# Nine dummy products ahead of the transposes of the first quad's shift

**Profiler page.** One profiled execution on the slowest core, in us unless ns is written; L12 is line 12 of the kernel. 1 busy time (PEld: TensorE's weight loads), 2 busy tenths in 40 slices (PEclk: granted clock), 3 DMA queues, 4 the chain that ended last, 5 costly groups with the idle time before them and its releaser, 6 DMA issues.

```text
span 234.2 us, 3794 instructions; the slowest of 8 cores (230.9 to 234.2 us)
## 1 busy us (share of the span) xinstructions
PE 208.1 (89%) x1400; PEld 146.9 (63%) x1400; DVE 165.5 (71%) x386; ACT 113.0 (48%) x185; POOL 73.5 (31%) x104
## 2 busy tenths in 40 slices
PE   8549899869999999999697778769898999999995
PEld 3347779659899969879677323524343444444894
DVE  4938969987632857878898879878889887604312
ACT  6136609035361861871675631515565567853210
POOL 3440129106979434513765162105000000001000
PEclk9955999797679999999999999976999999999999
DMA  5999970000000000009009053092000000000001
GB/s 110 282 241 320 345 273 8 0 3 1 3 0 3 0 0 3 0 19 163 0 0 179 4 109 71 7 289 77 0 0 3 1 3 1 4 0 0 3 0 45
DMA packets 19298, 15.04 MB, mean 64 GB/s; under 512 B 13200, under 2 KB 16720, under 8 KB 19280
## 3 DMA queue, kind: packets, MB, share of 16 engines
q1 hardware_dynamic: 19280, 14.80, 24.5%
HBM read 11.38 MB, written 0.26 MB: 50 GB/s over the span
## 4 chain that ended last, share of the span: by engine, by line
PE 38%; issue 25%; DVE 16%; DMA 9%; POOL 7%; SPq 2%; ACT 2%; POOLq 0%; DVEq 0%; ACTq 0%
PE P L1577 9%; PE P L1606 5%; PE P L1589 5%; DMA s_buf<-in_L_cond_w_w 4%; DMA pos_i<-in_pos 3%; PE P L1507 3%; PE P L1538 2%; PE P L1523 2%; PE P L1878 2%; DMA work<-s_buf 2%; POOL s_buf L671 2%; PE P L1529 2%; PE P L1561 1%; POOL s_buf L606 1%; DVE s_buf L843 1%
## 5 line engine op out<-in xcount | busy, mean ns | idle before, releaser
L1162 DVE TENSOR_REDUCE pmax<-P 128x1 f32<-128x512 f32 x64 | 42.0, 687 | 8.2 <-PE P L1725 8.0
L1481 ACT ACTIVATE s_buf<-P 128x1024 f32<-128x1024 f32 x32 | 32.8, 1024 | 17.4 <-PE P L1766 17.0
L1725 PE MATMUL P<-work,q_st 96*128 96x512 bf16 x64 | 25.0, 415 | 2.7 <-DVE pmax L1162 1.2
L562 POOL TENSOR_TENSOR nrm<-nrm,minus_half 128x2 f32<-128x2 f32 x13 | 10.2, 788 | 54.1 <-DVE nrm L760 53.4
L1517 PE MATMUL P<-ones_bf 128*128 128x512 bf16 x79 | 22.5, 412 | 2.1 <-DVE ones_bf L850 1.1
L1766 PE MATMUL P<-q_st,work 98*128 98x256 bf16 x128 | 20.5, 285 | 0.0
L1778 PE MATMUL P<-s_buf,v_all 128*32 128x256 f32 x256 | 20.2, 391 | 0.1
L1589 PE MATMUL P<-w_hi,h_hi 128*128 128x256 f32 x64 | 19.1, 298 | 0.0
L1589 PE MATMUL P<-w_lo,h_hi 128*128 128x256 f32 x64 | 18.1, 283 | 0.0
L1589 PE MATMUL P<-w_hi,h_lo 128*128 128x256 f32 x64 | 18.1, 283 | 0.0
L1354 ACT ACTIVATE s_buf<-P,small 128x256 f32<-128x256 f32 x32 | 13.4, 470 | 9.5 <-PE P L1577 7.5
(11 more groups left out here) (227 smaller groups left out, 452.9 us busy)
## 6 DMA issues: line engine op xcount, KB each, us to landing
v_all<-in_L_cond_W SPq DMA_DIRECT2D x2, 1024.0 KB, 17.6
work<-in_L_cond_adaln_w SPq DMA_DIRECT2D x1, 1536.0 KB, 22.8
s_buf<-in_L_cond_w_w SPq DMA_DIRECT2D x2, 704.0 KB, 7.7
x_tok<-in_x SPq DMA_DIRECT2D x1, 768.0 KB, 11.8
work<-in_L_cond_Wm SPq DMA_DIRECT2D x1, 768.0 KB, 15.4
w_qkv<-in_L_cond_qkv_w SPq DMA_DIRECT2D x1, 768.0 KB, 11.8
s_buf<-in_L_cond_w_w SPq DMA_DIRECT2D x1, 640.0 KB, 9.4
work<-in_L_cond_Wm SPq DMA_DIRECT2D x1, 512.0 KB, 6.7
```

Of the source, the lines that this page charges most:

```text
L1162: v.tensor_reduce(out=pmax[:, m, hd, t, half:half + 1], in_=bank, axis=AX.X, op=ALU.max).then_inc(bank_used, 1)
L1481: a.activation(probs[:, b % (PV_LAG + 1), :], (P01, P23)[b % 2][:, :], ACT.Exp).then_inc(p_ready, 1)
L1725: return mm(bank, q_st[0:SP_ROWS, h, t * P:(t + 1) * P], k_st[0:SP_ROWS, h, half * BANK:(half + 1) * BANK], start=True, stop=True)
```

**Starting point.**

| what | value |
|---|---|
| time, median of 3 runs | 237.55 us (236.18 to 246.11) |
| the profiled execution's own time | 235.99 us |
| its span (slowest core, core 0) | 234.2 us |
| spans of cores 0 to 3 | 234.2, 232.6, 233.8, 233.2 us |
| their mean granted TensorE clock | 0.934, 0.941, 0.927, 0.941 |
| spans of cores 4 to 7 | 230.9, 232.3, 232.5, 231.5 us |
| their mean granted TensorE clock | 0.948, 0.949, 0.934, 0.948 |
| busy on core 0, share of the span | PE 89%, DVE 71%, ACT 48%, POOL 31% |
| dummy products (line 1517) on core 0 | 79, 22.5 us busy |
| row maxima (line 1162) on core 0 | 64, 687 ns each |

**Task.**

```python
x_mod = _rms(x) * (1.0 + scale_msa[:, None, :]) + shift_msa[:, None, :]
q, k, v = jnp.split(x_mod @ qkv_w, 3, axis=-1)      # 16 heads of 16
q = _rms(q, lnq_w)
k = _rms(k, lnk_w)
q, k = _rope(q, k, pos)
scores = jnp.einsum('bhqd,bhkd->bhqk', q, k) / jnp.sqrt(jnp.float32(Dh))
attn = jax.nn.softmax(scores, axis=-1)
attn_out = jnp.einsum('bhqk,bhkd->bhqd', attn, v)
```

**Patch.** A constant is added, and one call of `keep_warm` in front of `shift_rows(0)`. The products write BU_BANK, the upper half of P01; `shift_rows` writes the lower half.

```diff
@@ -74,6 +74,7 @@
 WARM_S5 = (18, 2, 2)
 WARM_KEYS = (3, 5, 9, 10)
 WARM_TAIL = (2, 3, 2, 10, 5)
+WARM_ROWS = 9
 PV_LAG = 2
 OUT_AT = 4
 PART_AT = 22
@@ -1816,6 +1817,7 @@
                 if entry[2] <= LAST_MAX[0]:
                     keep_warm(1, BU_BANK)
                 if entry[2] == LAST_MAX[0] + 1:
+                    keep_warm(WARM_ROWS, BU_BANK)
                     shift_rows(0)
             for n in range(NQ):
                 if n == 0:
```

**Effect.** The edit saved 0.51% of the run time.

| | before | after |
|---|---|---|
| time, median of 20 runs | 237.56 us | 235.83 us |
| ratio after to before | | 0.9949, 95% interval 0.9925 to 0.9973 |
| profiled execution's own time | 235.99 us | 235.98 us |
| its span (slowest core) | 234.2 us (core 0) | 234.2 us (core 4) |
| spans of cores 0 to 3 | 234.2, 232.6, 233.8, 233.2 us | 232.3, 233.4, 233.7, 231.8 us |

The kernel is faster by 0.5%, some 1.2 us. (The medians differ by more, 1.7 us, because 8 of the 20 executions before and only 4 of the 20 after took 244 us or more, with a mean clock of 0.85 to 0.87 on some cores where it was recorded; the ratio leaves these out.) The two profiled executions show nothing of the gain in their spans, so the stretch behind the shift has to be read by itself.

A forecast was written before the change was run, and what follows sets the result against it. The prediction took the slowest core to bound the kernel, and VectorE's maxima the stretch at full clock. Free dummies save 1.4 us: 237.55 - 1.4 gives about 236.1 us, between 234.0 and 238.4.

The forecast's parts named there:

- The price: nothing: In TensorE's gap before the shift's transposes: nine products take about 1.98 us, end 0.4 us before the transposes could start, cost nothing.
- The gain per core: 1.4 us, bounded by VectorE: From first shift transposes to next quad's: core 0 falls from 11.8 to 10.4 us, not further, because of VectorE's maxima.
- Most cores keep the clock: Behind the gap before the shift's transposes: the dummy products were expected to hold TensorE's clock on most cores.
- The gain of the kernel: 1.4 us: Whole kernel: core 0 falls from 234.2 to 232.8 us; the slowest core bounds the gain at about 1.4 us, 0.6%.
- The way to the other side: In the gap: clock falls anyway, dummies take 4.0 us at half clock, transposes come 1.6 us later; about 239.2 us.

**Why the prediction was right.**

**The main cause.** Nine products fill an idle gap of TensorE and so keep its clock at full speed in the work behind it. Before, TensorE stood idle for 2.2 us, waiting for VectorE, and on five of eight cores the granted clock fell to 0.50 (1.2 GHz) in the gap or within 2 us behind it and stayed there for 3 to 7 us; from the transposes of the first quad's shift to those of the next quad's they needed 11.0 to 12.1 us, a stretch that the other three did in 10.4 us. After, all eight cores have a clock of 1.00 (2.4 GHz) there and need 10.3 or 10.4 us. The time fell by 0.5% (ratio 0.9949, 0.9925 to 0.9973), about 1.2 us. With nine products of 16 columns in the same place, which leave 2.0 us of the gap idle, the ratio was 0.9995 and the clock fell on five of eight cores again. With the nine full products behind the transposes instead of in front, the gap stayed, the clock fell on five of eight, and the ratio was 1.0055.

**The price: nothing.** The prediction reckoned nine products at 0.22 us each, 1.98 us, in a gap of some 2.4 us. They began at 153.04 us on core 0, and the transposes came at 155.42 us, released by VectorE as before, after 0.27 us of idle (0.4 us had been reckoned). On all cores the transposes start 0.22 to 0.23 us behind the start of VectorE's last step, before and after. This step held. Its limit was measured with eighteen products: the cores were 1.68 us later in the mean than with nine (233.85 against 232.17 us), close to the 1.6 us by which the eighteen outlast the gap.

**The gain per core: 1.4 us, bounded by VectorE.** Forecast for core 0 from its stretch of 11.8 us against 10.4 us on a core at full clock. It came out so: 10.3 to 10.4 us on every core. Half clock held for some 7 of the 11.8 us on core 0, not for all of them. In the whole stretch after, VectorE is busy for 9.41 us of 10.38 and TensorE for 8.49; before, TensorE was busy for 11.15 of 11.80. So VectorE sets the pace for most of the stretch and a faster TensorE has little left to bring. At its head TensorE does set the pace: the nine products behind the transposes lengthened the stretch by 1.9 to 2.0 us on the cores at full clock. Cores that had lost less won less: 0.6 us where half clock had held for some 3 us and the stretch had been 11.0, nothing where it had been 10.4; 0.7 us in the mean of the eight.

**Most cores keep the clock.** An understatement: the stretch was at full clock on 16 of 16 cores in the two profiles of the changed kernel, and in 28 timed executions of it no core of 224 had a mean clock under 0.936 over its span, against 107 of 248 in 31 of the kernel before. The mean is a coarse sign that misses short falls, so how often a core with nine products still falls is not known beyond the 16. Before, only some cores lost the clock, with the same 2.2 us gap on all. No run here shows what picks them. That it is some and not all agrees with the Trainium skill, page "TensorE: Matmul & The Clock Gate", section "What's actually happening", which says that the monitor of TensorE's activity runs free of the kernel and that its phase differs from run to run. By the same section of the Trainium skill full speed is not the default: it is released by activity. The run with 16 columns agrees, since nine more instructions with 0.37 us of busy time changed nothing.

**The gain of the kernel: 1.4 us.** The sum was 237.55 - 1.4 = 236.1 us; measured were 235.83 us and a ratio worth 1.2 us. Where the argument went by one profile, though, it was lucky. It took core 0 as the slowest, core 2 (233.8 us) as falling with it, and cores 1 and 5 (232.6 and 232.3 us) as the bounds behind them. It passed over core 3, which stood at 233.2 us and would have cut the gain to 1.0 us had it kept its clock before; its stretch happened to be 11.0 us, so that it too had 0.6 us to win. In the profiled execution after, core 0 did fall (to 232.3 us, with an earlier arrival also), but core 4 had become the slowest with 234.2 us, the span of before: it came to the shift at 157.2 us, 2.3 us behind core 3, after a longer wait and a half-clock spell at 78 to 84 us that have nothing to do with the change. Which core is slow, and when it arrives, is drawn anew in each execution (153.6 to 158.4 us over the profiles here, one of 661.6 us aside). Only the many executions show the gain of the kernel: when the changed kernel was run again beside the kernel before, the mean core fell by 0.82 us, and the slowest of eight by 1.22 us, from 234.94 to 233.72 us. That the slowest gains more than the mean is to be expected where a core becomes the slowest partly by having lost its clock here; that reading was argued, not tested.

**The way to the other side** (the clock falls all the same, the dummies run at half speed and delay the transposes; 239.2 us) did not occur in front of the transposes. With the products behind them it did: there nine took 3.20 us on a core that had lost its clock against 2.12 us on one that had not, and the kernel took 238.6 us.

**What to carry to other kernels.**

Where TensorE waits some 2 us for another engine and has dense work behind the wait, read the granted clock of the next microseconds on every core and not only on the slowest; if it falls on some, a few large dummy products in the gap are free as long as they end before the releaser does, and they must stand in front of the wait, not behind. Fill less than the gap: four products of 0.22 us gave ratios of 0.9952 and 0.9924 in two runs, as much as nine, and eighteen cost 1.7 us over nine. What such a change is worth is the difference between cores of the same execution with and without the fall, at most down to the next engine's bound; two single profiles can hide it, since waits and spells of half clock elsewhere move the cores by more than that.

**What the runs showed of the hardware.**

- The clock can fall inside the idle time or well after it. On a core with 2.01 us of idle up to 154.93 us it was still 0.98 from 156 to 157 us and 0.50 from 157 us; on core 0 before it was 0.84 already in the last 0.8 us of the gap.
- The length of an idle time alone doesn't settle whether the clock falls. Behind 2.2 us of idle the clock of the kernel before fell on five cores of eight and not on the other three. With four products 1.36 us in front of the transposes were followed by no fall on eight cores. A wait of 0.91 us later in the stretch was followed by a fall on one core of eight with eighteen products, and on none of sixteen with nine.
- A third level, 0.81, was seen in all five profiles of usual length that were taken for the experiments, for some 4 or 5 us near 105 us, on two or on four cores of one die. In the second profile of the changed kernel, moreover, cores 6 and 7 ran their last 14 us, in the dense products of the MLP, at 0.81, with 28.1 and 28.4 us from their last score product to the end where the other cores needed 26.7 to 26.8 us. Core 7 in that run, and behind the dots core 4 at 105 us and at 220 us:

```profile
214.00:220.00 6.00, 5.70 (x42) 4.91 (x43) 1.89 (x7) 1.62 (x3) 0.00 (x0) 1.00 0.01 3
220.00:226.00 6.00, 6.00 (x39) 5.68 (x38) 1.16 (x2) 0.60 (x1) 0.00 (x0) 0.81 0.00 0
...
105.00:107.00 2.00, 2.00 (x13) 1.84 (x12) 1.07 (x3) 1.29 (x4) 0.17 (x1) 0.81 0.22 46
220.00:226.00 6.00, 6.00 (x46) 5.79 (x45) 1.38 (x2) 1.20 (x2) 0.00 (x0) 1.00 0.01 3
```

  The Trainium skill, page "TensorE: Matmul & The Clock Gate", section "Seeing it yourself", tells of a peak-current limiter that takes a whole die to 13/16 of the clock. The level agrees with 0.81. That the whole die is taken agrees from 105 to 107 us, where cores 4 to 7 of that run all have 0.81, but not from 25 to 35 us, where cores 4 and 5 alone have it, and not from 220 to 232 us, where cores 4 and 5 stayed at 1.00 with TensorE as busy.
- One execution of the kernel with four products took 663.56 us in place of 235, on all eight cores alike, with a granted clock of 1.00 throughout. TensorE alone was slow: two groups of its page, duration in ns behind the comma, are

```profile
L1518 PE MATMUL P<-ones_bf 128*128 128x512 bf16 x83 | 73.7, 1107 | 1.1 <-DVE ones_bf L851 1.1
L1163 DVE TENSOR_REDUCE pmax<-P 128x1 f32<-128x512 f32 x64 | 44.1, 691 | 113.3 <-PE P L1726 112.4
```

  against 414 and 688 ns in the changed kernel. So the granted clock of a profile can read 1.00 while TensorE runs far below its speed. The cause stays open.
